# Routing to the experts in two phases, with the first slot product behind the graph sums

### Which function is being tuned?

```python
h = layernorm(x)
x = x + h @ wc + segment_mean((h @ wn)[dst], src) + bias      # 41,250 edges
t = layernorm(x)
probs = softmax(t @ Wr + br)
G, idx = max(probs), argmax(probs)
x = x + G * (relu(t @ W1[idx] + b1[idx]) @ W2[idx] + b2[idx])
```

### Which lines change?

The first seven blocks (`FIRST`) are routed in a first phase, the last three in a second. The first phase fills the first three expert tiles (`R1`, six units) and nothing else; units of the seven blocks beyond those six, and all of the last three blocks, are placed by the second phase into the other eleven tiles. The sums of the last two blocks are interleaved by halves, and the first phase's ranks and slot product lie between and behind them. VectorE takes the first node indices inside the norm of block 8, and the norm of the first gathered tile inside that of block 9. The turn, router and logits of the last two blocks move around and into the first up-projection; the second phase's ranks, slot product and the gates' product lie in and between the passes of tiles 0 to 2. The number of tiles stays 14. Logits are joined earlier in each block's sums, ranks follow one block sooner, and `warm` is cut to ten products.

```diff
-PAIRED = NT - 4
+FIRST = NT - 3
+PAIRED = NT - 2
+R1 = ((FIRST * P - NEXP * (U - 1)) // U) // 2
+K1 = 2 * R1
-AHEAD = 4
+AHEAD = R1 + 3
...
+                pool.wait_ge(s("rows_stored"), 16 * FIRST)
+                pool.wait_ge(s("nodes_ready"), 1)
+                for j in range(R1):
                     gather_rows(j)
-                pool.wait_ge(s("exp_rows"), 2)
+                pool.wait_ge(s("last_rows"), 16 * (NT - FIRST))
+                pool.wait_ge(s("nodes_ready"), 2)
+                for j in range(R1, AHEAD):
+                    gather_rows(j)
+                pool.wait_ge(s("exp_rows"), 4)
...
-                act.wait_ge(s("rows_stored"), 16 * NT)
+                act.wait_ge(s("rows_stored"), 16 * FIRST)
                 act.wait_ge(s("w1_loaded"), 16 * NEXP)
                 act.wait_ge(s("experts_ready"), 1)
                 own = w1_copy(0)
+                if fast:
+                    second_norm(NT - 2, "last_rows")
                 xs_evac(0)
+                if fast:
+                    parts_copy(NT - 2)
+                    second_norm(NT - 1, "last_rows")
+                    parts_copy(NT - 1)
                 later = w1_copy(1)
                 xs_evac(1)
                 relu(0, own).then_inc(s("hT_ready"), 1)
                 xs_evac(2)
+                act.wait_ge(s("shift_ready"), 1)
+                nc.scalar.activation(expo[:, :, :], shifted[:, :, :], ACT.Exp).then_inc(s("exp_ready"), 1)
                 for j in range(1, R - 1):
+                    if j + 1 == R1:
+                        act.wait_ge(s("experts_ready"), 2)
                     own, later = later, w1_copy(j + 1)
+                    if j + 1 == R1:
+                        xs_evac(j + 1)
                     relu(j, own).then_inc(s("hT_ready"), 1)
-                    if j + 2 < R:
+                    if j + 2 < R and j + 2 != R1:
...
+            def first_nodes():
+
+                dve.wait_ge(s("at_slots"), 1)
+                nodes(bankC, 0, R1)
...
+                h_evac(0)
+                dve.wait_ge(s("experts_ready"), 1)
+                half_w1(1)
+                xs_norm(2)
+                choose(PAIRED, 2)
+                add_hot(PAIRED)
+                V.tensor_tensor(shifted[:, :, :], logit[:, :, :], over_exp(top[:, :]), ALU.subtract).then_inc(s("shift_ready"), 1)
+                dve.wait_ge(s("last_rows"), 16 * (NT - FIRST))
+                dve.wait_ge(s("w2_loaded"), 16 * NEXP)
+                w2_copy(0)
+                h_evac(1)
+                dve.wait_ge(s("ranked"), FIRST + 1)
+                tiled = ch.mark(V.tensor_scalar(tiles_i[:, :], bankA[2][:, 0:NEXP], U / 2 - 0.5, 1.0 / U, ALU.add, ALU.mult))
+                ranked = rank_of(FIRST, NT)
...
+                experts_of(K1, UN, tiles_to[:, :])
+                dve.wait_ge(s("at_slots"), 2)
+                nodes(bankA[3], R1, R)
+                for h in range(2):
+                    V.tensor_copy(exp_row[h * U:(h + 1) * U, R1:],
+                                  exp_f[h * U:(h + 1) * U, K1:].rearrange("p (j t) -> p t j", t=2)[:, h, :]
+                                  ).then_inc(s("exp_rows"), 1)
+                w2_copy(1)
+                dve.wait_ge(s("nodes_ready"), 2)
+                ch.link(V.tensor_copy(out_f[:, :], node_i[:, :]))
+                ch.link(V.tensor_tensor(out_i[:, :], out_f[:, :], empty[:, :], ALU.add))
...
+                h_evac(2)
+                xs_norm(3)
+                dve.wait_ge(s("at_slots"), 3)
                 ch.link(V.tensor_copy(got[:, :, :], bankR[:, 0:3 * R].rearrange("p (v j) -> p v j", v=3)))
                 ch.link(V.tensor_tensor(gate_s[:, :], got[:, 0, :], got[:, 1, :], ALU.add))
                 ch.link(V.tensor_tensor(gate_s[:, :], gate_s[:, :], got[:, 2, :], ALU.add))
                 ch.link(V.tensor_scalar(gate_s[:, :], gate_s[:, :], 1.0 / GATE_SCALE, None, ALU.mult))
-                dve.wait_ge(s("rows_stored"), 16 * NT)
-                dve.wait_ge(s("w2_loaded"), 16 * NEXP)
-                dve.wait_ge(s("experts_ready"), 1)
-                w2_copy(0)
+                dve.wait_ge(s("experts_ready"), 2)
+                w2_copy(2)
+                xs_norm(4)
+                for j in range(R1 - 1):
+                    add_b2(j)
+                    result(j)
...
+                choose(NT - 4, 1)
+                add_hot(NT - 4)
+                first_units()
+                two_counts(NT - 2)
+                graph_out(NT - 2)
+                second_norm(NT - 2, c, first_nodes)
+                first_left()
+                graph_out(NT - 1)
+                second_norm(NT - 1, c, lambda: xs_norm(0))
+                choose(NT - 3, 1)
+                add_hot(NT - 3)
                 rest()
...
+                if fast:
+                    warm(bankB, 6)
+                    second_turn(NT - 2)
+                    pe.wait_ge(s("xT2_ready"), NT - 1)
+                    warm(bankB, 4)
                 pe.wait_ge(s("experts_ready"), 1)
-                xs_turn(0)
+                xs_turn(0, first=True)
+                if fast:
+                    router(NT - 2)
+                    join(NT - 2)
                 pe.wait_ge(s("w1_loaded"), 16 * NEXP)
-                up(0, None)
-                pe.wait_ge(s("sent_ready"), 2)
-                to_slots(1, bankR, 0, NPAY - 1).then_inc(s("at_slots"), 1)
+                pe.wait_ge(s("xs_out"), 1)
+                up(0, 0, {1: last_turn, 2: last_router, 3: last_join} if fast else None)
+                pe.wait_ge(s("xT2_ready"), NT)
                 xs_turn(1)
                 h_turn(0)
                 xs_turn(2)
-                up(1, 1)
+                up(1, 1, {2: last_ranks})
                 pe.wait_ge(s("w2_loaded"), 16 * NEXP)
                 down(0, 0)
+                last_slots()
                 h_turn(1)
+                up(2, 0)
+                pe.wait_ge(s("experts_ready"), 2)
                 xs_turn(3)
-                with pe.Fori(1, R // 2 - 1) as m:
+                down(1, 1)
+                gate_slots()
+                h_turn(2)
+                xs_turn(4)
+                up(3, 1)
+                down(2, 0)
+                h_turn(3)
+                xs_turn(5)
+                with pe.Fori(2, R // 2 - 1) as m:
...
+                def last_sums():
+                    a, b = NT - 2, NT - 1
+                    pe.wait_ge(s("x1_ready"), a - 1)
+                    pe.wait_ge(s("dve_route"), 1)
+                    rank(a - 3).then_inc(s("ranked"), 1)
+                    two_counts(a)
+                    pe.wait_ge(s("lhs_ready"), a + 2)
+                    for d in range(NT):
+                        partial(d, 0, range(1))
+                        if d == 1:
+                            join(a - 2)
+                        if d == HB + 1:
+                            second_turn(a - 1)
+                    pe.wait_ge(s("x1_ready"), b - 1)
+                    pe.wait_ge(s("lhs_ready"), b + 2)
+                    for d in range(NT):
+                        last = partial(d, 1, range(1))
+                        if d == 3:
+                            router(a - 1)
+                    last.then_inc(s("sums_half"), 1)
+                    first_ranks()
+                    for d in range(NT):
+                        last = partial(d, 0, range(1, 2))
+                        if d == 3:
+                            join(a - 1)
+                    last.then_inc(s("sums_done"), 1)
+                    for d in range(NT):
+                        last = partial(d, 1, range(1, 2))
+                    last.then_inc(s("sums_done"), 1)
+                    first_slots()
```

More of the change, by code:

```diff
@@ L178, in build @@
         mid = sb("mid", [P, NT * NS // 2 + 2 * KC * H], f32)
-        rows = mid[:, 0:R * ROW].rearrange("p (j c) -> p j c", j=R)
+        rows = mid[:, 0:(R - R1) * ROW].rearrange("p (j c) -> p j c", j=R - R1)
         wide_iota = mid[:, 0:T_WIDE]
@@ L272, in build @@
         tiles_i = sb("tiles_i", [P, NEXP], i32)
-        before = sb("before", [P, NEXP, NEXP], f32)
+        before = sb("before", [P, 2, NEXP, NEXP], f32)
         tiles_to = sb("tiles_to", [P, NEXP], f32)
@@ L691, in _, with block_out @@
             with act.If(slow == 0):
[L692 to L696, removed]
+                def block_out(i, par, first=False):
+                    act.wait_ge(s("sums_done"), i + 1)
+                    widen(i + 2, par)
                     if not first:
                         parts_copy(i - 1)
[L699 to L703, removed]
+                    second_norm(i, "rows_stored" if i < FIRST else "last_rows")
+                for i in range(NT - 2):
+                    block_out(i, i % 2, first=i == 0)
+                parts_copy(NT - 3)
+                rest(True)
             with act.Else():
@@ L859, in _, with second_norm @@
             V.tensor_copy(b1T[:, :], bankC[:, 0:NEXP * KC]).then_inc(s("b1_ready"), 1)
-            def second_norm(i, ch):
```

(145 more changed lines are left out.)

219 lines of the change are left out of this document (117 added, 102 removed).

### What does the profiler show before the change?

How to read it: one execution, slowest core, us unless ns; L and a number is a source line. 1 busy time by engine, 2 the same in 40 slices (tenths; PEclk the granted TensorE clock), 3 DMA queues, 4 the chain that set the end, 5 groups by cost and what they waited for, 6 DMA issues and landing times.

```text
span 336.3 us, 7385 instructions
## 1 busy us (share of the span) xinstructions
PE 318.7 (95%) x2029; PEld 177.1 (53%) x2030; DVE 218.0 (65%) x794; ACT 195.7 (58%) x545; POOL 69.8 (21%) x67
## 2 busy tenths in 40 slices
PE   8999999999999999999999985889999999999991
PEld 3557567576576666767777732243333344333330
DVE  4999999999999972446566666264444444445440
ACT  3979879879789778444454242065444444555520
POOL 1120000000000005800000004773333333334322
PEclk9999999999999999999999999599999999999998
DMA  7940099300000000780010399663112112111110
GB/s 231 356 112 0 5 364 387 120 0 0 0 0 0 1 2 0 242 323 33 36 61 31 101 362 331 209 182 101 59 60 62 52 51 62 52 63 48 61 53 7
DMA packets 16922, 35.50 MB, mean 106 GB/s; under 512 B 1798, under 2 KB 2602, under 8 KB 16894
## 3 DMA queue, kind: packets, MB, share of 16 engines
q1 hardware_dynamic: 11694, 21.77, 18.3%
q0 software_dynamic: 3616, 10.57, 10.1%
q10 hardware_dynamic: 1584, 2.84, 2.3%
HBM read 29.98 MB, written 6.30 MB: 108 GB/s over the span
## 4 chain that ended last, share of the span: by engine, by line
PE 78%; DVE 6%; issue 3%; DMA 1%; ACT 1%; POOL 0%; POOLq 0%; DVEq 0%
PE bankB L1393 16%; PE bankA L1298 14%; PE bankA L1393 13%; PE bankA L1235 9%; PE bankB L1260 8%; PE bankC L1279 7%; DVE ring L800 2%; PE bankC L1417 2%; PE bankT L1384 2%; DMA mid<-node_rows,node_i 1%; PE bankR L1218 1%; PE bankT L1325 1%; PE bankR L1333 1%; PE bankA L1466 1%; DVE ring L798 1%
## 5 line engine op out<-in xcount | busy, mean ns | idle before, releaser
L800 DVE TENSOR_SCALAR ring<-tabs,lists 128x280 bf16<-128x280 f16 x330 | 80.6, 293 | 1.1
L529 ACT ACTIVATE ring<-tabs,lane_half 128x128 bf16<-128x128 f16 x208 | 65.8, 394 | 0.1
L1298 PE MATMUL bankA<-beta,lhs 128*128 128x512 f32 x200 | 53.0, 405 | 0.0
L1395 PE MATMUL bankA<-xrow,part 128*64 128x512 f32 x112 | 50.4, 592 | 0.0
L1393 PE MATMUL bankA<-w_sb,part 128*64 x112 | 50.4, 593 | 0.0
L669 ACT COPY xrow<-w_sb 128x2048 f32 (+1 forms) x14 | 25.8, 1843 | 36.3 <-PE bankB L1395 29.6
L1235 PE MATMUL bankA<-ring 128*128 128x280 bf16 (+27 forms) x603 | 46.3, 228 | 0.4 <-DVE ring L800 0.3
L660 ACT ACTIVATE part<-bankC,b1T 128x64 f32<-128x64 f32 x112 | 24.7, 329 | 30.5 <-PE bankC L1417 29.6
L1235 PEld LDWEIGHTS bankA<-ring 128*128 128x128 bf16 x603 | 40.2, 97 | 3.7 <-DVE ring L800 1.0
L1298 PEld LDWEIGHTS bankA<-beta,lhs 128*128 128x128 f32 x200 | 35.4, 189 | 6.3 <-issue 0.2
L468 POOL DMA_INDIRECT result<-mid,out_i x14 | 24.4, 1744 | 65.6 <-DVE mid L1020 65.6
(11 more groups left out here) (172 smaller groups left out, 458.4 us busy)
## 6 DMA issues: line engine op xcount, KB each, us to landing
w_sb<-in_L_ffn_W SPq DMA_DIRECT2D x16, 1024.0 KB, 11.0
node_rows<-xrow ACTq DMA_DIRECT2D x10, 257.0 KB, 3.1
xrow<-in_x SPq DMA_DIRECT2D x9, 256.0 KB, 8.4
w_graph<-in_L_gnn_wn SPq DMA_DIRECT2D x4, 256.0 KB, 4.7
w_graph<-in_L_gnn_wc SPq DMA_DIRECT2D x1, 1024.0 KB, 8.1
tabs<-tables POOLq DMA_DIRECT2D x1, 348.0 KB, 6.5
bias_b<-in_L_gnn_bias POOLq DMA_DIRECT2D x1, 256.0 KB, 4.3
mid<-node_rows,node_i POOLq DMA_INDIRECT x14, 4.0
```

What stands on the lines that cost most here:

```text
L529: last = nc.scalar.activation(ring[:, r, 0:P], iota16[:, 0:P], ACT.Sign, scale=-1.0, bias=lane_half[:, bass.ds(i * TPC + r, 1)])
L800: last = V.tensor_scalar(ring[:, r, P:OH], iota16[:, :], key[:, bass.ds(i * TPC + r, 1)], 1.0 if r in on_act else 2.0, ALU.is_equal, ALU.mult)
L1298: last = mm(bankA[par][:, :], lhs[:, par, d, :], beta[:, a, d, :], start=d == 0 and a == 0, stop=True, skip_group_check=True)
L1395: last = mm(bank[U:P, :], tokens[:, c * P + U:(c + 1) * P], copied[:, c * H:(c + 1) * H], start=c == 0, stop=c == KC - 1, skip_group_check ...
```

### How long did it take before?

| what | us |
|---|---|
| median of three runs | 338.23 (337.38 to 339.67) |
| the profiled execution's own time | 338.23 |
| its span | 336.3 |
| PE busy | 318.7 (95%) |
| DVE busy | 218.0 (65%) |
| ACT busy | 195.7 (58%) |
| POOL busy | 69.8 (21%) |
| mean granted TensorE clock | 0.987 |
| busy PE in 200 to 210 us of the span | 6.45 |
| busy PE in 210 to 214 us of the span | 2.54 |

### What happened to the run time?

New time over old: 1.0292, so slower.

The changed kernel takes 348.22 us (346.72 to 349.02) beside 337.81 us of the kernel before: ratio 1.0292, 95% interval 1.0259 to 1.0324. It is slower by 10.4 us, and the two ranges do not meet. The ratio and its interval come from the single executions; the quotient of the two medians is 1.031. The profiled execution took 349.02 us, the slowest of four, with a span of 347.2 us. PE is busy for 318.2 us, as before (318.7), and idle for 29.0 instead of 17.6 us; the mean granted clock is 0.970 beside 0.987.

A forecast was written before the change was run, and what follows sets the result against it. TensorE was taken to bound the kernel outside the changed stretch, where it waits on routing, indices, gather and first up-projection. 8.7 us gained and 8.6 lost sum near zero: 337.5 us, between 331 and 342.5.

The forecast's parts named there:

- 8.7 us gained: Start of the second up-projection: from 221.71 us before to near 213 us, through earlier node indices less some 1.3 us.
- 8.6 lost: New waits before tiles 3 and 4, at the second slot product, inside the passes, and from earlier joins and late stores.
- Node indices at about 194 us, 10 us earlier: First slot product right behind the last sums (evacuation at 193.02), so indices come at about 194 instead of 203.83 us.
- The gather was left at its 4.90 us: First row gather, between indices and first up-projection: 4.90 us before the change, with no change to it forecast.
- 1.3 us given back between the rows' arrival and the first up-projection: ScalarE's weight copy and block 8 norm before the first evacuation, last blocks' turns and router inside the first up-projection: 1.3 us.
- The second up-projection 8.7 us earlier, at half clock before it as ever: Start near 213 instead of 221.71 us; the half clock stays because the wait for the gather stays.
- Waits of 3.4 us before tile 3, 2.3 before tile 4, 0.7 at the second slot product, and 1.4 for ranks and slots inside the passes: New TensorE waits; at tile 3, VectorE's second routing and other work precede its norm, and tile 2's up-projection covers only part.
- 0.8 us for earlier joins and the late stores: Smaller losses from joining logits earlier and from late stores: about 0.8 us of the 8.6 us lost.
- The strongest way to slower: the clock drops again behind the wait at tile 3, 341.5 us: The 3.4 us wait drops the clock, the down-projection behind takes twice its 3.4 us: about 341.5 us; slower had chance 0.29.

### Why was the prediction wrong?

The prediction was 337.5 us, within 331 to 342.5 us, and near no change; measured were 348.22 us, 10.4 us slower. (The prediction's own terms, 8.7 us gained and 8.6 lost, add up to 338.1 us; no reason is given for the last 0.6.)

**The main cause** is GpSimd's list of transfers, which delays a store and a bias that VectorE waits for: undoing this gave 7.2 of the 10.4 us, together with the waits that hid behind it. In the second phase GpSimd has one list in order: eleven row gathers and two bias gathers, then the first result's store and the third bias. Most take 1.30 us (1.00 us busy, 0.30 between them), and the thirteen gathers last from 228.83 to 247.41 us. Before the change the list was through at 226.2 us, ahead of the first result, which began at 228.92. Now the first store goes out at 247.72, 2.4 us after its result, and lands 5.18 us later. VectorE waits 7.04 us for it with the single output buffer, because it takes the first two results back to back, and the evacuation of tile 3's up-projection stands behind that in VectorE's order: TensorE starts tile 4 at 256.05 us, 10.2 us later than before. Behind this store the third bias is held in the same way: with a second output buffer and an earlier norm of tile 4, VectorE waited 7.63 us for that bias. These two edits took the time to 345.02 us, and spreading the list between the stores to 341.03 us: 7.2 us for the three together, 4.0 of them for the order of the list alone. How the other 3.2 us divide between list, buffer and VectorE's order is not shown.

**The second cause** is the first gather, which meets the late loads of down-projection weights (five of 1 MB); holding three of them back until it had landed gave 4.2 us alone (344.02 us) and 4.5 us on top of the others (336.56 us). All edits together give 11.7 us, more than the whole 10.4 us. The kernel that is left is 1.3 us faster than the one before; whether that comes from the early routing or from the edits, which were not tried on the kernel before, is not shown.

By place, the forecast missed 5.9 us ahead of the second up-projection (8.7 us gained forecast, 2.8 measured) and 4.4 us from there to the fifth (8.6 us lost forecast, 13.0 measured).

Point by point:

- *Node indices at about 194 us, 10 us earlier.* Right: 194.49 instead of 203.83 us.
- *The gather was left at its 4.90 us.* Wrong, and the first step that failed. It took 8.05 us. Before the change it was issued at 204.90 us, near the end of the late loads, now at 195.55, in their midst: the DMA share is full (1.02 to 1.04) from 194 to 206 us, and before the change it was 0.97 in 200 to 210 and 0.59 in 210 to 214 us. With three of the loads held back the gather, issued at 195.51 us, had landed when they were issued at 199.05, after at most 3.5 us. The Trainium skill, on its page "DMA: Bandwidth & Descriptors", section "Queues, rings and completion order", says that each DMA engine takes turns between the queues that have work, a packet at a time. The traces agree in so far as the gather took 8.05 us beside the loads and at most 3.5 us with three of them held back; the size of a turn no run here shows.
- *1.3 us given back between the rows' arrival and the first up-projection.* Too small. From the norm of the first rows to the up-projection it is 5.0 us (203.62 to 208.62) and was 2.2 (209.89 to 212.09), so 2.8 us: the router and logits of block 8 stand in between at half clock, and TensorE waits 1.58 us there for VectorE, which first norms block 9. Another 0.7 us goes into the work of the last blocks inside the first up-projection (10.28 us to the second up-projection instead of 9.62).
- *The second up-projection 8.7 us earlier, at half clock before it as ever.* The half clock was right (0.50 in 206 to 210 us). The gain was 2.8 us (218.90 us), for the two reasons above.
- *Waits of 3.4 us before tile 3, 2.3 before tile 4, 0.7 at the second slot product, and 1.4 for ranks and slots inside the passes.* The places were right and the sizes near: 2.36, 3.05 and 0.44 us, and 1.2 us for the products (0.40, 0.41 and 0.41). But taking away the wait before tile 4 alone changed nothing for the better (349.41 us): TensorE then waited 5.26 us for the evacuation of tile 3's up-projection. Such waits do not simply add up.
- *0.8 us for earlier joins and the late stores.* This is the step behind the main cause. The late stores were seen and put at a part of 0.8 us; the list ahead of them was never added up, though the profile before had its length: fourteen row gathers and two biases from 204.90 to 226.22 us, 1.33 us each. From the second to the fifth up-projection the kernel lost 13.0 us (37.15 instead of 24.12) where 8.6 were forecast.
- *The strongest way to slower: the clock drops again behind the wait at tile 3, 341.5 us.* It did drop (0.72 in 234 to 240 us), and once more behind the wait at tile 4, and both cost time on TensorE. But the end of GpSimd's list does not depend on them, and with such a drop at tile 3 still there (0.64 in 230 to 234 us) the kernel with the list spread, two buffers, the early norm and the loads held back took 336.56 us.

What stays open: how much the spread list would give without the second buffer and the early norm (not tried), and why it fell 2 us short of the 339.0 us expected of it. That expectation took the waits from a profiled execution of 346.64 us and set them off against a median of 345.02; the two profiled executions, 346.64 and 339.83 us, lie 6.8 us apart, so scatter between executions may be a part of it.

### What carries over to other kernels?

When a stage is split so that its first part starts earlier, write out the in-order list of every engine that serves it, GpSimd's issue list above all: work that used to be done before the consumer came now stands in front of the consumer's stores. Add up that list at its measured pitch (here 1.30 us for most indirect transfers, 1.45 on average over the thirteen) and place each transfer just ahead of its need. And look at what a transfer that moves earlier will run beside: here it met loads that it had nearly missed before. A single output buffer that was enough while results came 8 us apart is not enough when two come back to back. When one wait is removed and nothing is gained, look for the wait that ended last behind it, and remove both before judging either.

### What did the runs show of the hardware?

A row gather of 128 rows occupies GpSimd for 1.00 us in most cases (three of the eleven in the list took 1.34 to 1.82), with 0.30 us to the next, while its rows land 3.9 us after issue (the median of twelve in the changed kernel; two others, issued beside the late loads, took 8.0 us). The Trainium skill's page "Perfetto Trace Analysis", section "DMA Instruction — SWDGE (GPSIMD)", says that the profiled end of such an instruction is the end of generating descriptors and not of moving the data; the trace agrees with these two numbers. For an engine in order it is the first that counts for what stands behind it in the list, and the second for who waits for the data.

Not expected was where TensorE's idle time and half clock went when a wait was taken away: with tile 4's norm early the waits of 3.05 and 0.97 us became one of 5.26 us, the granted clock was 0.53 in 250 to 254 us and 0.62 in 254 to 258 us, and the time did not fall (349.41 us).

The clock did not follow from the length of a wait alone. Ahead of tile 3 TensorE stood idle for nearly the same time in every run (2.36 to 2.39 us). Behind it the granted clock stayed at 1.00 in 234 to 238 us in the profiled executions with early norm and two buffers, with the spread list and without it; with the early norm alone it was 0.68 there, and with the two buffers alone 0.60. One profiled execution of each kernel does not tell why.
